# An attention and feed-forward kernel: seven single-bank places in PSUM for all products and turns, and the rounding of inputs on GpSimd

## The chip, the cores and the metric

One core of a Trainium2 chip. The metric is the device time of the program in microseconds (us), the median over runs. Engines are named as in the profile: PE (TensorE, matmuls), PEld (its weight loads), DVE (VectorE), ACT (ScalarE), POOL (GpSimd), SP (SyncE, which here issues every DMA). PSUM has eight banks of 128 x 512 float32.

## The reference, cut to what matters

```python
# cond: x (16, 256, 512), mask (16, 512); 16 heads of 16
Q, K, V = (proj(Wq), proj(Wk), proj(Wv))
att = jnp.einsum('bhqd,bhkd->bhqk', Q, K) * (1.0 / math.sqrt(Dh))
att = att + b[0]
att = att * m + (1.0 - m) * NEG_INF
att = jax.nn.softmax(att, axis=-1)
y = jnp.einsum('bhqk,bhkd->bhqd', att, V)
# ffn: group-wise ternary weights (groups of 64), SwiGLU, RMS norm
gu = jnp.einsum('bsd,hd->bsh', y, ternary_quant(w_gate_up))
h = jax.nn.silu(gate) * up
out = jnp.einsum('bsh,dh->bsd', rms_norm(h), ternary_quant(w_proj))
x = x + out
```

All in float32. The kernel gets near float32 precision by splitting a number in a rounded leading part and a rest (type fp32r) and multiplying the parts.

## The kernel before, in words

The program has two stages. The first (function attention) does the attention of the 16 batches, about 1054 us; the second (feed_forward) does the rest, and the change does not touch it.

Attention works on one batch after another, 32 **units** to a batch, 8 to a **step** (`st`); step st takes the four heads of group st. In every unit (function `step` in the PE part) PE makes two things for two heads each, an odd and an even one, which lie on partitions 64 and up and on partitions 0 and up, so that a pair of matmuls uses the two halves of the array's rows:

- the **max products** (`max_pair`, L772): 128 queries against 512 keys. DVE reduces them to the negated maximum of each query (L580). When a group has all of its maxima, PE turns them (L670), ACT copies them (L479), POOL splits them (L391, L393), and SP writes them with four DMAs (`load_max`, L294) into rows of `qk`, so that the later product subtracts the maximum by itself.
- the **scores** (L732) of the group two steps back, which ACT exponentiates into `probs` (L487). They begin with a wait for those DMAs (`max_in`, at j == 0 of a step).

In every second unit PE also multiplies `probs` by the values (`values`, L783, four matmuls on four column strips, which the trace shows as eight).

Between units stand the **turns** (a table, `turns_of`): of the maxima (at units 0, 8, 16, 24), the four projections qk of the next batch (units 3, 6, 10, 13; L655), the two v projections (21, 27; L664), and four transposes of the result y (20, 23, 25, 26; L674). ACT or DVE copies what a qk turn gives (L453, L570), ACT rounds it (`lead`, L460), POOL subtracts (L386), SP stores both parts in DRAM (L260), and once all four tiles are stored SP loads them, spread over partitions, as the next batch's `qk` (`load_qkx`, L269, L270, L275: 10 DMAs for each of four groups). ACT likewise rounds the input x (`lead_x`, L443), POOL takes the rest (L377).

PSUM: `ring` has three slots of two banks each, handed in turn to max product, scores, max product, ...; `av_ps` is one bank for the values, `misc` one bank for every turn. `slot_free` makes PE wait for the reduction or exponential that last read a slot, `after` for the copy of the turn before:

```python
def ring_slot(par, unit, side):
    place = 2 * NG * UNITS * par + 2 * unit + side
    return (place + (place >= RING_SKIP)) % RING
```

The order on each engine is written out by hand, each engine runs its own in order, and semaphores tie them. Beside all this the kernel quantizes one 16th of the feed-forward weights with each batch (ACT L499, DVE L596 to L609, POOL L403 to L409, at units CAST_AT, SUM_AT, COMPARE_AT). In one batch SP issues in this order: load_max of the last group of the batch before, x, store of tiles 0 and 1, load_max of group 0, store of tiles 2 and 3, load_max of group 1, load_qkx 0 and 1, load_max of group 2, load_qkx 2 and 3, y, three stores and three loads of weights. Batches 1 to 14 stand in a hardware loop, where a wait's value comes from a register and is worked out by register instructions (L92).

Of the kernel before, what the change touches and what calls it, by code (L numbers as in the profile page):

```python
# [25 lines left out]
P = 128  # L26
NB, C, T = 16, 256, 512
NH, DH = 16, 16
GH = 4
# [26 lines left out]
RING = 3  # L56
RING_SKIP = 2 * NG * UNITS + 2 * 28


def ring_slot(par, unit, side):  # L60

    place = 2 * NG * UNITS * par + 2 * unit + side
    return (place + (place >= RING_SKIP)) % RING


def last_user(batch, par, unit, side):

    slot, back, u, p, s = ring_slot(par, unit, side), 0, unit, par, side
    while True:
        if s == 0:  # L70
            s, u, back = 1, u - 1, back + 1
            if u < 0:
                u, p = u + NG * UNITS, 1 - p
        else:
            s = 0
        if isinstance(batch, int):
            at = NG * UNITS * batch + unit - back
            if at < 0:
                return None
            if (s == 1 and at < 2 * UNITS) or (s == 0 and at >= NG * UNITS * NB):  # L80
                continue
        if ring_slot(p, u, s) == slot:
            return s, back
# [13 lines left out]
def attention(nc, x, mask, wq, wk, wv, b, w_gate_up, w_proj, parts_d, bias_d, y_d, wgu_d, wp_d, gu_n, qk_even, gu_in):  # L97
    with ExitStack() as ctx:
# [63 lines left out]
        qk_copied = sem("qk_copied")  # L162
# [43 lines left out]
        def turns_of(first, last):  # L206

            turns = {}
            for st in range(NG):
                if not (first and st == 0):  # L210
                    turns[UNITS * st] = ("max", st - 1)
            if not last:
                turns.update({3: ("qk", 0), 6: ("qk", 1), 10: ("qk", 2), 13: ("qk", 3), 21: ("v", 0), 27: ("v", 1)})
            if not first:
                turns.update({20: ("y", 0), 23: ("y", 1), 25: ("y", 2), 26: ("y", 3)})
            return turns
# [12 lines left out]
        def _(sp):  # L229
# [48 lines left out]
            def load_qkx(batch, par, g):  # L278

                wait(sp, scored, UNITS * (4 * batch - 2 * NG + g + 1), sp_passed)  # L280
                load_side(par, 0, g)
                load_side(par, 1, g)
                load_bias(batch, par, g)
# [27 lines left out]
            def body(batch, half, par, first, last):  # L311
# [7 lines left out]
                if not last:  # L319
                    for i in (0, 1):  # L320
                        store_parts(batch + 1, 1 - par, i)
                load_max(group, par, 0)
                if not last:
                    for i in (2, 3):
                        store_parts(batch + 1, 1 - par, i)
                load_max(group + 1, par, 1)
# [6 lines left out]
                else:  # L333

                    sp.wait_ge(scored, UNITS * group)
# [32 lines left out]
        def _(pool):  # L368
# [5 lines left out]
            def split_x(batch):  # L374
                for k in range(CT):
                    wait(pool, x_lead, CT * batch + k + 1)
                    pool.tensor_tensor(xl[:, k, :], xs[:, k, :], xh[:, k, :], ALU.subtract).then_inc(x_split, 1)  # L377

            def split_qk(batch, i):
                slot = i % 2  # L380
                tile = 4 * batch + i
                wait(pool, qk_copied, tile + 1)

                wait(pool, parts_out[slot], 64 * batch + 32 * (i // 2))
# [30 lines left out]
            def body(batch, half, par, first, last):  # L415
# [8 lines left out]
                split_max(group)  # L424
                if not last:
                    split_qk(batch + 1, 2)
                    split_qk(batch + 1, 3)
                split_max(group + 1)
# [9 lines left out]
        def _(act):  # L438
            def lead_x(batch):
                wait(act, x_in, 16 * batch + 16)  # L440
                wait(act, v_ready, 2 * batch)
                for k in range(CT):
                    act.activation(xh[:, k, :], xs[:, k, :], ACT.Copy).then_inc(x_lead, 1)  # L443

            lead_x(0)
            for i in range(3):
                act.wait_ge(wt_ready, i + 1)
                act.activation(w_h[:, i, :, :], misc[:, :].rearrange("p (k o) -> p k o", k=CT), ACT.Copy).then_inc(wt_lead, 1)

            def copy_q(batch, i):  # L450
                wait(act, qk_ready, 4 * batch + i + 1)
                wait(act, qk_split, 4 * batch + i - 1)
                act.activation(qk_f[:, i % 2, :], misc[:, :], ACT.Copy).then_inc(qk_copied, 1)  # L453

            def lead(batch, i):
                tile = 4 * batch + i
                wait(act, qk_copied, tile + 1)

                wait(act, parts_out[i % 2], 64 * batch + 32 * (i // 2))
                act.activation(parts[:, i % 2, 0, :], qk_f[:, i % 2, :], ACT.Copy).then_inc(lead_done, 1)  # L460

            def copy_v(batch, par, i):
                wait(act, v_ready, 2 * batch + i + 1)
                for k in range(2):
                    act.activation(vx[:, par, 2 * i + k, :, 0:DH],
                                   misc[:, C * k:C * k + C].rearrange("p (h d) -> p h d", d=DH), ACT.Copy).then_inc(v_copied, 1)

            for i in range(4):
                if i < 2:
                    copy_q(0, i)  # L470
                lead(0, i)
            act.wait_ge(v_fill, 2)
            copy_v(0, 0, 0)
            copy_v(0, 0, 1)

            def copy_max(group):
                wait(act, max_turned, group + 1)
                wait(act, max_split, group)
                act.activation(max_f[:, :], misc[0:GH * TT, 0:P], ACT.Copy, scale=1.0 / SHIFT).then_inc(max_copied, 1)  # L479

            def exps(group, j, slot):
                unit = UNITS * group + j
                k, half = j // 2, j % 2
                wait(act, scored, unit + 1)
                if half == 0:
                    wait(act, av_done, TT * (group - 1) + k + 1)
                act.activation(probs[:, k, 2 * half:2 * half + 2, :], ring[slot][:, :, :], ACT.Exp).then_inc(exp_done, 1)  # L487
# [13 lines left out]
            def step(batch, par, st, turns, exp_group, av_group):  # L501
                for j in range(UNITS):
# [4 lines left out]
                    if kind == "max":  # L507
                        copy_max(4 * batch + i)
                    if exp_group is not None:
                        exps(exp_group, j, ring_slot(par, unit, 1))  # L510
                    if kind == "qk":
                        if i < 2:
                            copy_q(batch + 1, i)
                        lead(batch + 1, i)
                    if kind == "v":
                        copy_v(batch + 1, 1 - par, i)
                    if unit == 0 and 3 in turns:
                        lead_x(batch + 1)
                    if turns and unit in CAST_AT:
                        n = CAST_AT.index(unit)  # L520
                        cast_w(batch, n // 3, n % 3)

# [8 lines left out]
            copy_max(4 * NB - 1)  # L531
            for st in range(2):
                step(NB, 0, st, {}, 4 * NB + st - 2, 4 * NB + st - 3)
# [3 lines left out]
        def _(dve):  # L537
# [13 lines left out]
            def rest_of_w(i):  # L551
                dve.wait_ge(wt_lead, i + 1)
                dve.tensor_tensor(w_l[:, i, :, :], misc[:, :].rearrange("p (k o) -> p k o", k=CT), w_h[:, i, :, :],
# [12 lines left out]
            def copy_k(batch, half, par, i):  # L566
# [3 lines left out]
                dve.scalar_tensor_tensor(out=qk_f[:, i % 2, :], in0=misc[:, :], scalar=SCALE, in1=mask_b[:, par, :],  # L570
                                         op0=ALU.mult, op1=ALU.mult).then_inc(qk_copied, 1)

            copy_k(0, 0, 0, 2)
# [611 lines left out]
```

## Time and profile before

| what | us |
|---|---|
| median of three runs (1794.23 to 1795.19) | 1794.36 |
| the profiled execution, its own time | 1795.63 |
| its span, first to last instruction | 1793.8 |
| PE busy | 1581.3 |
| DVE busy | 987.2 |
| ACT busy | 993.9 |
| POOL busy | 606.1 |
| attention: its last DVE instruction starts at | 1053.25 |

The page's line per slice gives the busy share of an engine in tenths for 40 equal slices. The first 23 slices are attention, where PE stands at 8 and DVE at 7; the rest is feed-forward with PE at 9. The granted clock of PE over the span is 0.979.

### The profile page before, as it was taken

What the parts mean: (1) busy time and instruction counts of PE and PEld (TensorE: products, weight loads), DVE (VectorE), ACT (ScalarE), POOL (GpSimd) and SP (SyncE); (2) the same over time, 40 slices, a digit from 0 to 9 for tenths busy, and PEclk for the clock granted to TensorE, in tenths of its full rate; (3) what the DMA queues carried; (4) which work ended last, traced back from release to release, by engine and by line L of the source; (5) the groups of instructions that cost most, each with busy time, mean ns of one, the idle gap of its engine ahead of it and who ended that gap; (6) DMA issues with size and microseconds to landing.
All of it is one profiled execution on the core that took longest, in us unless ns stands there. A gap on an engine that the chain in (4) does not pass through costs nothing. (4 is left out here: it accounts for less than half of the span.)

```text
span 1793.8 us, 27573 instructions
## 1 busy us (share of the span) xinstructions
PE 1581.3 (88%) x8524; PEld 972.0 (54%) x8524; DVE 987.2 (55%) x1197; ACT 993.9 (55%) x1453; POOL 606.1 (34%) x594
## 2 busy tenths in 40 slices
PE   4688888888888888888888779999999999999997
PEld 3333333333333333333333248888888888888886
DVE  1778777877787787778778732232323232323232
ACT  2377777677777777777777673333433333333332
POOL 2334333433443343344333312232323242424221
PEclk9699999999999999999999999999999999999998
DMA  4544344344434443443434331010101010101010
GB/s 138 154 113 144 105 128 149 110 126 128 146 104 131 134 134 101 131 148 113 132 107 128 105 95 47 24 47 24 47 25 47 24 47 25 48 23 47 1 47 24
DMA packets 108240, 159.37 MB, mean 89 GB/s; under 512 B 14576, under 2 KB 46064, under 8 KB 108176
## 3 DMA queue, kind: packets, MB, share of 16 engines
q1 hardware_dynamic: 108176, 158.49, 29.4%
q8 instruction: 43, 0.70, 0.2%
q14 instruction: 21, 0.17, 0.0%
HBM read 100.43 MB, written 56.69 MB: 88 GB/s over the span
## 5 line engine op out<-in xcount | busy, mean ns | idle before, releaser
L580 DVE TENSOR_REDUCE neg_max<-ring 128x2 f32<-128x1024 f32 x512 | 613.1, 1220 | 218.7 <-PE ring L772 218.6
L487 ACT ACTIVATE probs<-ring 128x1024 f32<-128x1024 f32 x512 | 521.6, 1023 | 228.4 <-PE ring L732 226.4
L979 POOL TENSOR_TENSOR ssq<-ssq,sq 128x512 f32<-128x512 f32 x120 | 168.0, 1400 | 451.6 <-ACT sq L1027 451.6
L1055 DVE TENSOR_TENSOR h<-up_ps,silu 128x512 f32<-128x512 f32 x128 | 88.5, 691 | 412.9 <-PE up_ps L1124 344.3
L783 PE MATMUL av_ps<-probs,vx 128*32 128x512 f32 x2048 | 276.6, 612 | 2.0 <-ACT probs L487 2.0
L1025 ACT ACTIVATE hh<-h 128x512 fp32r<-128x512 f32 x128 | 80.9, 632 | 254.2 <-DVE h L1055 254.2
L1124 PE MATMUL gate_ps<-yh,wgu 128*128 128x512 f32 x512 | 199.5, 390 | 1.2 <-POOL power L968 1.2
L1112 PE MATMUL out_ps<-wp,hh 128*128 128x512 f32 x512 | 200.1, 391 | 0.4 <-DVE hl L1059 0.4
L1112 PE MATMUL out_ps<-wp,hl 128*128 128x512 f32 x512 | 199.3, 389 | 0.0
L1124 PE MATMUL gate_ps<-yl,wgu 128*128 128x512 f32 x512 | 199.2, 389 | 0.0
L1124 PE MATMUL up_ps<-yh,wgu 128*128 128x512 f32 x512 | 199.2, 389 | 0.0
L1124 PE MATMUL up_ps<-yl,wgu 128*128 128x512 f32 x512 | 199.2, 389 | 0.0
L386 POOL TENSOR_TENSOR parts<-qk_f,parts 128x512 fp32r<-128x512 f32 x64 | 82.0, 1282 | 342.7 <-ACT parts L460 342.7
L732 PE MATMUL ring<-qk_even 52*128 52x512 f32 x512 | 117.5, 454 | 77.4 <-DVE neg_max L580 76.7
L1019 ACT ACTIVATE silu<-gate_ps 128x512 f32<-128x512 f32 x128 | 76.7, 599 | 195.2 <-PE gate_ps L1124 195.2
L732 PE MATMUL ring<-qk_odd 52*128 52x512 f32 x512 | 114.0, 445 | 69.6 <-DVE neg_max L580 69.0
L772 PE MATMUL ring<-qk_even 50*128 50x512 f32 x512 | 123.6, 485 | 16.1 <-DMA qk_even<-parts_d 15.6
L1059 DVE TENSOR_TENSOR hl<-h,hh 128x512 fp32r<-128x512 f32 x128 | 88.7, 693 | 88.0 <-ACT hh L1025 88.0
L772 PE MATMUL ring<-qk_odd 50*128 50x512 f32 x512 | 120.1, 465 | 1.3 <-DVE neg_max L580 1.3
L732 PEld LDWEIGHTS ring<-qk_even 52*128 52x128 f32 x512 | 49.8, 190 | 124.5 <-DVE neg_max L580 106.8
L732 PEld LDWEIGHTS ring<-qk_odd 52*128 52x128 f32 x512 | 48.3, 186 | 118.2 <-DVE neg_max L580 100.4
L1124 PEld LDWEIGHTS gate_ps<-yh,wgu 128*128 128x128 f32 x512 | 96.1, 188 | 21.9 <-POOL power L968 1.4
(95 smaller groups left out, 2169.2 us busy)
## 6 DMA issues: line engine op xcount, KB each, us to landing
parts_d<-parts SPq DMA_DIRECT2D x128, 256.0 KB
qk_even<-parts_d SPq DMA_DIRECT2D x128, 128.0 KB
qk_odd<-parts_d SPq DMA_DIRECT2D x128, 128.0 KB
xs<-in_x_dram SPq DMA_DIRECT2D x16, 512.0 KB, 3.5
qk_even<-parts_d SPq DMA_DIRECT2D x128, 64.0 KB
wf<-in_L_ffn_w_gate_up_dram SPq DMA_DIRECT2D x32, 256.0 KB, 2.8
qk_odd<-parts_d SPq DMA_DIRECT2D x128, 64.0 KB
y_d<-y_s SPq DMA_DIRECT2D x16, 512.0 KB, 3.0
```

Source lines behind the costliest of these rows:

```text
L386: pool.tensor_tensor(parts[:, slot, 1, :], qk_f[:, slot, :], parts[:, slot, 0, :], ALU.subtract).then_inc(qk_split, 1)
L487: act.activation(probs[:, k, 2 * half:2 * half + 2, :], ring[slot][:, :, :], ACT.Exp).then_inc(exp_done, 1)
L580: dve.tensor_reduce(out=neg_max[:, st_par, :].rearrange("p (o c) -> p c o", o=2)[:, j, :], in_=ring[slot][:, :, :], axis=AX.X, op=ALU.max, ...
L732: last = pe.matmul(ring[slot][:, odd, :], qk[gpar][rows, 1, pair, P * k:P * k + P], qk[gpar][rows, 0, pair, :], start=True, stop=True)
L772: last = pe.matmul(ring[slot][:, odd, :], qk[par][rows, 0, pair, P * q:P * q + P], qk[par][rows, 1, pair, :], start=True, stop=True)
L783: last = pe.matmul(av_ps[32 * h:32 * h + 32, :], vx[:, par, k, GH * g + h, :], probs[:, k, h, :], start=(k == 0), stop=(k == TT - 1), tile ...
L979: pool.tensor_tensor(ssq[:, par, :], ssq[:, par, :], sq[:, f % 2, :], ALU.add).then_inc(ssq_done, 1)
L1025: act.activation(hh[:, f % 2, :], h[:, f % 2, :], ACT.Copy).then_inc(hh_done, 1)
L1055: dve.tensor_tensor(h[:, f % 2, :], up_ps[f % 2][:, :], silu[:, f % 2, :], ALU.mult).then_inc(h_done, 1)
L1059: dve.tensor_tensor(hl[:, f % 2, :], h[:, f % 2, :], hh[:, f % 2, :], ALU.subtract).then_inc(hl_done, 1)
L1112: last = pe.matmul(out_ps[i][:, :], part[:, f % 2, P * i:P * i + P], wp[:, f, :], start=(f == 0 and part is hh), stop=(f == FT - 1 and par ...
L1124: last = pe.matmul(bank[f % 2][:, :], wgu[:, k, col + P * f:col + P * f + P], part[:, par, k, :], start=(k == 0 and part is yh), stop=(k = ...
```

## The change

- `ring` becomes seven places of one bank; `misc` is gone. Max products, scores and turns all take places from it, by a table that is made once (`ring_order`); after five of the turns one place is passed over. In a unit PE's order is now: max product of the even head, scores of the odd, scores of the even, max product of the odd, each in its own place, with its own wait and its own semaphore increment. DVE reduces 128 x 512 at a time, ACT exponentiates 128 x 512 at a time: 64 of each in a batch instead of 32.
- The turns stand at other units: maxima at 1, 10, 18, 24; qk at 5, 7, 9, 17; y at 19, 21, 25, 26; v at 23, 27. Units with an odd number have no product with the values.
- The leading parts of q, k and x are rounded by POOL (tensor_copy ahead of each subtraction) instead of ACT.
- SP's and POOL's order follows: three qk tiles, then the maxima of group 0, then the fourth tile. CAST_AT, SUM_AT and COMPARE_AT have other units, and the limit of a weight tile is computed one max product after its scale.
- Ahead of the loop the weights' transposes and the first projections have places of their own and don't wait for each other's copies.

The diff, cut to its core:

```diff
-RING = 3
-RING_SKIP = 2 * NG * UNITS + 2 * 28
...
+RING = 7
+TURNS = {1: ("max", -1), 5: ("qk", 0), 7: ("qk", 1), 9: ("qk", 2), 10: ("max", 0), 17: ("qk", 3), 18:
+         ("max", 1), 19: ("y", 0), 21: ("y", 1), 23: ("v", 0), 24: ("max", 2), 25: ("y", 2), 26:
+         ("y", 3), 27: ("v", 1)}
+SKIP_AFTER = (5, 7, 9, 17, 23)
+def ring_order():
+    order, place = [], 0
+    for unit in range(NG * UNITS):
+        taken = [("mx", unit, 0), ("sc", unit, 1), ("sc", unit, 0), ("mx", unit, 1)]
+        if unit in TURNS:
+            taken.append(("turn", *TURNS[unit]))
+        for what in taken:
+            order.append((what, place % RING))
+            place += 1
+        place += unit in SKIP_AFTER
...
-        ring = [ctx.enter_context(nc.psum_tensor(f"ring{i}", [P, 2, T], F32)) for i in range(RING)]
+        ring = [ctx.enter_context(nc.psum_tensor(f"ring{i}", [P, T], F32)) for i in range(RING)]
-        misc = ctx.enter_context(nc.psum_tensor("misc", [P, T], F32))
...
-        CAST_AT = [5, 8, 9, 10, 12, 13, 16, 18, 20]
-        SUM_AT = [10, 13, 21]
-        COMPARE_AT = [13, 21, 27]
+        CAST_AT = [0, 3, 4, 7, 9, 14, 17, 20, 21]
+        SUM_AT = [6, 16, 22]
+        COMPARE_AT = [8, 24, 26]
...
             def split_x(batch):
+                wait(pool, x_in, 16 * batch + 16, pool_passed)
+                wait(pool, v_ready, 2 * batch, pool_passed)
                 for k in range(CT):
+                    pool.tensor_copy(xh[:, k, :], xs[:, k, :]).then_inc(x_lead, 1)
...
+                pool.tensor_copy(parts[:, slot, 0, :], qk_f[:, slot, :]).then_inc(lead_done, 1)
                 wait(pool, lead_done, tile + 1)
...
-                act.activation(probs[:, k, 2 * half:2 * half + 2, :], ring[slot][:, :, :], ACT.Exp).then_inc(exp_done, 1)
+                act.activation(probs[:, k, 2 * half + odd, :], bank[:, :], ACT.Exp).then_inc(exp_done, 1)
...
-                dve.tensor_reduce(out=neg_max[:, st_par, :].rearrange("p (o c) -> p c o", o=2)[:, j, :],
-                                  in_=ring[slot][:, :, :], axis=AX.X, op=ALU.max, negate=True).then_inc(max_done, 1)
+                dve.tensor_reduce(out=neg_max[:, par, c:c + 1], in_=bank[:, :], axis=AX.X, op=ALU.max,
+                                  negate=True).then_inc(max_done, 1)
...
                     if with_max:
-                        slot_free(batch, par, UNITS * st + j, 0)
-                        max_pair(par, st, j)
+                        max_bank(batch, par, st, 2 * j)
...
                         for odd in (1, 0):
                             rows = slice(HALF * odd, HALF * odd + ROWS)
+                            bank_free(batch, ("sc", unit, odd))
+                            pe.matmul(ring[BANK["sc", unit, odd]][:, :], qk[gpar][rows, 1, pair, P * k:P * k + P],
+                                      qk[gpar][rows, 0, pair, :], start=True, stop=True).then_inc(scored, 1)
+                    if with_max:
+                        max_bank(batch, par, st, 2 * j + 1)
                     probs_times_v()
```

`bank_free` waits for the last reader of the place: with seven places, that is the one seven places back (six after a place that was passed over). The new functions are short:

```python
def max_bank(batch, par, st, i):
    odd, pair, q = i % 2, GP * st + i // (2 * TT), i // 2 % TT
    rows = slice(HALF * odd, HALF * odd + ROW_MAX)
    what = "mx", UNITS * st + i // 2, odd
    bank_free(batch, what)
    pe.matmul(ring[BANK[what]][:, :], qk[par][rows, 0, pair, P * q:P * q + P],
              qk[par][rows, 1, pair, :], start=True, stop=True).then_inc(max_scored, 1)
```

What the table moves, first on PE, in two units of the hardware loop without a turn. Before (L772 max products, L732 scores, L783 values, L92 register instructions):

```order
L92 REGISTER_ALU
L772 MATMUL ring2<-qk_even_49 128x512 [waits exp_done]
L772 MATMUL ring2<-qk_even_49 128x512
L92 REGISTER_ALU
L732 MATMUL ring0<-qk_odd 128x512 [waits max_done]
L732 MATMUL ring0<-qk_odd 128x512
L92 REGISTER_ALU
L772 MATMUL ring1<-qk_even_49 128x512 [waits exp_done]
L772 MATMUL ring1<-qk_even_49 128x512
L92 REGISTER_ALU
L732 MATMUL ring2<-qk_odd 128x512 [waits max_done]
L732 MATMUL ring2<-qk_odd 128x512
```

The scores wait for the reduction of the max product that stands right ahead of the last one. The same place now (L775 max products, L748 scores, L116 register instructions):

```order
L116 REGISTER_ALU
L775 MATMUL ring6<-qk_even_49 128x512 [waits exp_done]
L116 REGISTER_ALU
L748 MATMUL ring0<-qk_odd 128x512 [waits max_done]
L748 MATMUL ring1<-qk_odd 128x512 [waits max_copied]
L116 ISA
L775 MATMUL ring2<-qk_even_49 128x512 [waits max_done]
L116 ISA
L775 MATMUL ring3<-qk_even_49 128x512 [waits exp_done]
L116 REGISTER_ALU
L748 MATMUL ring4<-qk_odd 128x512 [waits exp_done]
L116 REGISTER_ALU
```

Each matmul has its own wait, and most have a register instruction ahead of them. In the loop's two batches the order has 159 rows of register instructions before and 264 now.

Second, on SP, the head of a batch in the loop. Before (L294 load_max, L260 store of a tile's two parts):

```order
L294 DMA qk_even<-max_p 1x8x128 [waits max_split]
L294 DMA qk_even<-max_p 1x8x128 x3
...
L260 DMA parts_d<-parts 8x16x512 [waits qk_split]
L260 DMA parts_d<-parts 8x16x512
L92 REGISTER_ALU
L260 DMA parts_d<-parts 8x16x512 [waits qk_split]
L260 DMA parts_d<-parts 8x16x512
L92 REGISTER_ALU
L294 DMA qk_odd<-max_p 1x8x128 [waits max_split]
L294 DMA qk_odd<-max_p 1x8x128 x3
```

And now (L315 load_max, L281 store):

```order
L281 DMA parts_d<-parts 8x16x512 [waits qk_split]
L281 DMA parts_d<-parts 8x16x512
L116 REGISTER_ALU
L281 DMA parts_d<-parts 8x16x512 [waits qk_split]
L281 DMA parts_d<-parts 8x16x512
L116 REGISTER_ALU
L281 DMA parts_d<-parts 8x16x512 [waits qk_split]
L281 DMA parts_d<-parts 8x16x512
L116 REGISTER_ALU
L315 DMA qk_odd<-max_p 1x8x128 [waits max_split]
L315 DMA qk_odd<-max_p 1x8x128 x3
```

A third store stands ahead of load_max of group 0; all else on SP keeps its order.

## Rows read from the trace of the kernel before

**Rows 1.** Who waited for whom, whole span: us in total, times, longest.
```profile
DVE neg_max L580 <- PE ring L772: 218.6, 204, 21.9
...
PE ring L732 <- DVE neg_max L580: 145.7, 187, 3.6
...
PE ring L772 <- DMA qk_even<-parts_d: 15.6, 1, 15.6
```

**Rows 2.** Windows, batches 1 to 14: length, busy (x) of PE, PEld, DVE, ACT, POOL, clock, DMA, GB/s.
```profile
107.30:974.70 867.40, 733.47 (x4540) 316.61 (x4536) 667.36 (x756) 628.77 (x855) 336.03 (x364) 0.99 0.42 126
```

**Rows 3.** PE timeline (start, length): turns of maxima opening batches 1 and 15, and the last.
```profile
107.27 0.28 PE L670 MATMUL misc<-ident,neg_max 128*16 128x128 f32 x1
...
974.73 0.28 PE L670 MATMUL misc<-ident,neg_max 128*16 128x128 f32 x1
...
1031.50 0.27 PE L670 MATMUL misc<-ident,neg_max 128*16 128x128 f32 x1 [1.18 <-DVE neg_max L580]
```

**Rows 4.** PE timeline, two units without a turn.
```profile
534.40 0.51 PE L772 MATMUL ring<-qk_odd 50*128 50x512 f32 x2
534.74 0.41 PE L732 MATMUL ring<-qk_odd 52*128 52x512 f32 x2
534.97 0.41 PE L772 MATMUL ring<-qk_odd 50*128 50x512 f32 x2
536.23 0.50 PE L732 MATMUL ring<-qk_odd 52*128 52x512 f32 x2 [0.85 <-DVE neg_max L580]
536.66 1.06 PE L783 MATMUL av_ps<-probs,vx 128*32 128x512 f32 x8
537.65 0.50 PE L772 MATMUL ring<-qk_odd 50*128 50x512 f32 x2
```

**Rows 5.** DVE timeline, instructions that follow without idle time.
```profile
562.08 1.23 DVE L580 TENSOR_REDUCE neg_max<-ring 128x2 f32<-128x1024 f32 x1 [1.90 <-PE ring L772]
563.22 0.68 DVE L570 SCALAR_TENSOR_TENSOR qk_f<-misc,mask_b 128x512 f32<-128x512 f32 x1
563.82 0.16 DVE L601 TENSOR_SCALAR wscale<-wabs 128x8 bf16<-128x8 f32 x1
```

**Rows 6.** ACT timeline: an exponential, then two roundings of x.
```profile
540.21 1.02 ACT L487 ACTIVATE probs<-ring 128x1024 f32<-128x1024 f32 x1 [0.76 <-PE ring L732]
541.13 1.14 ACT L443 ACTIVATE xh<-xs 128x512 fp32r<-128x512 f32 x2
```

**Rows 7.** PE timeline: a y turn, a unit, a v turn, the next unit.
```profile
517.87 0.66 PE L674 MATMUL misc<-ident,av_s 128*128 128x128 f32 x4
518.46 0.50 PE L772 MATMUL ring<-qk_odd 50*128 50x512 f32 x2
...
519.43 0.38 PE L664 MATMUL misc<-w_h,xh 128*128 128x256 f32 x1 [0.23 <-DVE y_s L591]
...
521.04 0.50 PE L772 MATMUL ring<-qk_odd 50*128 50x512 f32 x2
```

**Rows 8.** One line's instructions (L92), 500 to 575 us, on PE's sequencer: ns.
```profile
L92 PEldq ALU_OP  x82: 32/32/32, 501.7 to 573.5; - x82
```

**Rows 9.** Groups of POOL by form: busy us, mean ns.
```profile
L386 POOL TENSOR_TENSOR parts<-qk_f,parts 128x512 fp32r<-128x512 f32 x64 | 82.0, 1282 | 342.7 <-ACT parts L460 342.7
...
L976 POOL COPY ssq<-sq 128x512 f32<-128x512 f32 x8 | 4.9, 613 | 37.0 <-ACT sq L1027 37.0
```

**Rows 10.** SP timeline, DMA issues: start, time from the first to the last issue's end.
```profile
545.17 2.75 SPq L294 DMA_DIRECT2D qk_odd<-max_p  x4
...
578.12 0.34 SPq L269 DMA_DIRECT2D qk_odd<-parts_d  x1
...
582.78 0.32 SPq L269 DMA_DIRECT2D qk_odd<-parts_d  x1
```

**Rows 11.** DMA issues: count, KB each, median us from issue to landing.
```profile
wp_d<-wq SPq DMA_DIRECT2D x16, 128.0 KB, 2.0
...
probs<-in_L_cond_Wq_dram SPq DMA_DIRECT2D x1, 256.0 KB, 3.8
```

More of the change, by code:

```diff
@@ new lines, with happens, last_user @@
+ORDER = ring_order()
+BANK = dict(ORDER)
+def happens(batch, what):
+    if not isinstance(batch, int):
+        return True
+    if what[0] == "mx":
+        return 0 <= batch < NB
+    if what[0] == "sc":
+        return 2 * UNITS <= NG * UNITS * batch + what[1] < NG * UNITS * NB + 2 * UNITS
+    if what[1] == "max":
+        return 0 <= NG * batch + what[2] < NG * NB
+    return 1 <= batch <= NB - 1 if what[1] == "y" else 0 <= batch < NB - 1
+def last_user(batch, what):
+    at = [w for w, _ in ORDER].index(what)
+    while True:
+        at -= 1
+        if at < 0:
+            at, batch = len(ORDER) - 1, batch - 1
+            if isinstance(batch, int) and batch < 0:
+                return None
+        if ORDER[at][1] == BANK[what] and happens(batch, ORDER[at][0]):
+            return batch, ORDER[at][0]
@@ L195, in attention, with bank_of @@
         w_out = sem("w_out")
-        CAST_AT = [5, 8, 9, 10, 12, 13, 16, 18, 20]
-        SUM_AT = [10, 13, 21]
-        COMPARE_AT = [13, 21, 27]
+        CAST_AT = [0, 3, 4, 7, 9, 14, 17, 20, 21]
+        SUM_AT = [6, 16, 22]
+        COMPARE_AT = [8, 24, 26]
         def turns_of(first, last):
[L208 to L216, printed above, removed]
+            batch = 0 if first else NB - 1 if last else 1
+            return {unit: turn for unit, turn in TURNS.items() if happens(batch, ("turn", *turn))}
+        def bank_of(kind, i):
+            return ring[BANK["turn", kind, i]]
         def bodies(eng, body):
@@ L318, in body @@
                     load_x(batch + 2, par)
-                if not last:
-                    for i in (0, 1):
+                for _, (kind, i) in sorted(TURNS.items()):
+                    if kind == "qk" and not last:
                         store_parts(batch + 1, 1 - par, i)
[L322 to L326, printed above, removed]
+                    elif kind == "max" and i in (0, 1):
+                        load_max(group + i, par, i)
                 if not last:
@@ L789, in body @@
                 turns = turns_of(first, last)
[L790 removed]
                 for st in range(NG):
[L792 to L793 removed]
+                    step(batch, half, par, st, turns, not (first and st < 2), not (first and st < 3), True, first)
             bodies(pe, body)
[L796 to L797 removed]
             for st in range(2):
[L799 removed]
+                step(NB, NB // 2, 0, st, {TURN_UNIT["max", -1]: ("max", -1)}, True, True, False)
             for k in range((UNITS - AV_LAG) // 2, TT):
```

262 lines of the change are left out of this document (108 added, 154 removed).

## The prediction, made before the changed kernel was run

> **What bounds the kernel now.** I read the waits first. The largest ones of attention are DVE waiting for max products and PE waiting for DVE's reductions [rows 1]: two engines that wait for each other, so neither is full. The windows agree: over batches 1 to 14 PE is busy 733.5 us of 867.4, DVE 667.4, ACT 628.8, POOL 336.0, the DMA engines 42%, and the granted clock is 0.99 of full speed, thus 2.4 GHz nearly throughout [rows 2]. A batch takes (974.73 - 107.27) / 14 = 61.96 us [rows 3]. The timeline of PE shows the knot: in the two units from 534.40 to 537.65 (3.25 us) max product, scores and max product go out within 0.57 us and a bit, then the next scores stand until 536.23, because their slot is freed only by the reduction of the first max product [rows 4]. Behind them, in PE's own order, stand the values (0.99 us) and the next max product, so DVE has one reduction left and then idles. The wait is 536.23 less the 0.23 us after 534.97, 1.03 us. Without it the two units are **2.22 us** of PE.
>
> What PE could do by itself in a batch is thus 16 x 2.22 = 35.5 us, plus six turns for qk and v at 1.61, four y turns at 0.59 [rows 7] and four maxima at some 0.28 [rows 3]: 9.7 + 2.4 + 1.1, **48.7 us**. (The qk turn streams as many columns as the v turn, so I give it the same.)
>
> **The change, part by part.**
>
> *Seven single places.* The fourth product of a unit now waits for the reduction of the first max product of the unit before, and everything else for what is two units back. When PE is let through, two reductions are still ahead of DVE and a third comes with the product just issued: 3 x 0.60 = 1.8 us of work, more than the values take (0.99) and about a whole qk turn (1.61). The 1.03 us wait of a double unit goes; late next are the engines themselves.
>
> *Halved instructions.* On DVE a 1024-column reduction takes 562.08 to 563.22 = 1.14 us until the next starts, and a 512-column instruction 0.60 [rows 5]. A batch thus has 64 x 0.60 = 38.4 us instead of 32 x 1.14 = 36.5. DVE's other work is 667.4 / 14 - 36.5 = 11.2 us, so DVE holds **49.6 us**. On ACT two 512-column instructions take 1.14 us [rows 6], at most 0.12 more than one of 1024 (1.02); 32 x 0.12 = 3.8 us come, six roundings of 0.57 = 3.4 go, and ACT stays at 628.8 / 14 = 44.9, now some 45.3. Both beside other work.
>
> *Register instructions and increments.* The order shows 264 register rows in the loop for 159, 52 more in a batch. One lasts 32 ns on PE's sequencer [rows 8]: 0 (beside running matmuls) to 1.7 us. I take 0 for the sum, since PE turns out not to be the bound, and keep 1.7 for the range. A pair of matmuls on the two halves of the rows lasts 0.50 us in the trace, as one does [rows 4]; the new order alternates the halves, so I let the overlap stand and price its loss below.
>
> *Rounding on POOL.* Its copy of 128 x 512 takes 613 ns beside 1282 for the subtraction [rows 9]; six more are 3.7 us on an engine with 24 of 62 busy. For a tile the way from copy to store hardly changes: ACT's 0.57 becomes POOL's 0.61.
>
> *Moved turns and SP.* With the knot gone, a batch would be some 50 to 52 us. That is where SP comes in, which issues everything in its own order. I follow the longest chain from the fourth qk turn (unit 17), in us:
> - turn 1.6; one reduction ahead of it in DVE's order and the copy, 0.6 + 0.6, and PE's product before, 0.7: 1.9
> - POOL's copy and subtraction: 0.6 + 1.3 = 1.9
> - two store issues, 0.7 apart, and the landing of 256 KB. This kernel's landings of 128 to 256 KB run from 2.0 to 3.8 [rows 11]; a store of strided rows is nearest to the upper: 4.5
> - load_qkx for four groups: 582.78 - 578.12 = 4.66 each [rows 10]: 18.6
> - between them load_max of group 2: 2.75 [rows 10]
> - y and six weight transfers, seven issues of 0.46 to 0.69: 4.1
> - load_max of group 3: four issues, 0.69 apart, and the least landing, 2.0: 4.1
> - eight handovers between engines at 0.1: 0.8
>
> That is 40.3 us, and what lands is needed at unit 8 of the next batch. PE by itself gets from the turn in 17 to that unit in 37 to 38 us. So **PE stands at unit 8** for the maxima of group 3 (the wait is in front of the scores, and all else of PE is queued behind it). From there a second chain leads to unit 16: unit 8 (2.2), the third qk turn 1.6, copy 1.9, split 1.9, its store's issues 1.3, and only behind them on SP load_max of group 0, 4.1: 13.0, where PE by itself takes 11. Then 2.2 us to the turn in 17, and 0.5 for handovers. The cycle is 40.3 + 13.0 + 2.2 + 0.5 = **56.0 us** for a batch.
>
> *The sum.* 14 batches x (61.96 - 56.0) = -83.4. Batch 15 has no next batch to load for: from 974.73 to 1031.50 it takes 56.8 [rows 3], DVE's 49.6 less the two k copies, and one late load of maxima make 50: -7. In batch 0, which has scores for half of its units only and runs partly at the lower clock, I take half of a steady batch's gain, -3. Ahead of it PE stands 15.6 us for the first load [rows 1]; the first two tiles are ready earlier by the copies that PE no longer waits for, but SP is behind with its stores: -2 (between 0 and -4). The last two steps, where ACT is the bound: 16 x 0.06 to 0.12, +1. Together -94: 1795.6 - 94 = 1701.2 for the profiled execution, whose time is 1.3 above the median shown, so **1700 us**.
>
> **The skill weighed.** The trace shows a pair with a single increment at 0.50 us, as long as one matmul [rows 4]. The Trainium skill, "TensorE: Matmul & The Clock Gate", section "The cost: per-tile semaphore tail", speaks against what is done here: increments of packed matmuls are written one after another, about 26 ns each, and one on the last matmul is enough. By it, 64 more in a batch are an estimated 1.7 us on PE, which the forecast hides under SP's chain and which in the first rival would make PE, not DVE, the fuller engine; no row here has two increments in a pair.
>
> **The rivals.**
> 1. *SP keeps up* (landings nearer 2.0, handovers shorter; at 4 us less in the cycle SP no longer decides). Then the fuller engines do, DVE 49.6 and PE 48.7 to 50.4, and since turns of 1.6 us and y copies on DVE don't fall evenly, 52. For it: half of the 4 us lie in landings that I took from the upper row. Against: 41 us of issues are unavoidable, and the late ones all lie behind the fourth tile. 14 x 9.96 = 139, and 11 for the rest: 1644.
> 2. *The shared ring passes on late copies.* In `misc` a late copy stopped only the next turn, now it stops PE six or seven places later, 1.5 units or 2.5 us. A qk copy waits for the split of the tile two before, this one on POOL for a store to land: if that wait, 1 to 2 us, comes at three turns of a batch on top of the chain, a batch takes 60: 14 x 2 + 10 = 38 less, 1757. For it: the third tile's store slot is free only 4.5 us after the first one's issue.
> 3. *Slower: the halves no longer overlap*, as a wait, a register instruction and an increment stand between any two products. Four matmuls one after another are 4 x 0.23 = 0.92 us for 0.57; 32 x 0.35 = 11.2, and 1.7 for registers, put PE at 61.6 without any wait; with turns unevenly placed and the maxima still late at two places, 64.5. That is 14 x 2.5 = +36, 1830. It decides from a unit that costs 0.4 us more. Against it: a register instruction (32 ns) fits into the 200 ns of a matmul, and pairs need not start together to overlap.
> 4. *It doesn't do what it says*: PE still stops at each unit for DVE. The depth is only 1.75 units, but it was 1.5 of which half an instruction of 1.22 us was unusable. 1790.
>
> **Chances.** Forecast (54 to 58 us a batch) 0.50, rival 1 0.23, rival 2 0.18, rival 3 0.06, rival 4 0.03. The range reaches from rival 1 to rival 2, 1640 to 1758, and leaves out the last two and the tails. A measurement here can tell about 0.2%, 3.6 us. Faster 0.92, same 0.02, slower 0.06.
>
> **What the profile after would show.** Right: a batch of about 56 us between turns; the wait of scores for reductions gone to a tenth; new waits of scores for a DMA from max_p at units 8 and 16, 2 to 3 us each; SP nearly without idle time; DVE busy near 50 of 56. Wrong at the first step if PE still waits for DVE in plain units; wrong in the chain if no wait for max_p appears (rival 1), if PE waits for q, k or v copies (rival 2), or if two matmuls of a unit start 0.2 us apart without a wait between them (rival 3).

## The result, and the profile after

The changed kernel takes **1954.4 us** (median of 4 runs, 1950.14 to 1957.22) beside 1794.8 of the kernel before: a ratio of 1.089 (95% interval 1.086 to 1.091). The prediction said 1700 us, in a range of 1640 to 1758, and gave slower a chance of 0.06. It is wrong in sign and in size, and none of its rivals is what happened.

The profiled execution took 1957.2 us, with a span of 1955.4. The waits, whole span (us in total, times, longest), in answer to [rows 1]:

```profile
DVE neg_max L591 <- PE ring L775: 397.8, 220, 33.7
...
ACT wb L510 <- DMA wf<-in_L_ffn_w_proj_dram: 225.5, 16, 38.7
...
PE ring L775 <- ACT probs L498: 188.6, 16, 14.0
...
PE ring L775 <- DMA qk_even<-parts_d: 31.2, 1, 31.2
PE ring L748 <- DMA qk_even<-max_p: 17.9, 8, 2.7
PE ring L748 <- DMA qk_odd<-max_p: 15.5, 8, 2.2
```

L775 are the max products, L748 the scores, L591 the reductions, L498 the exponentials, L510 the casts of weights. PE's wait for reductions, 145.7 us in the scores before, is down to 7.0 in all (5.4 in L775, 1.6 in L748), as forecast, and the waits for `max_p` that the prediction announced are there. But two lines are new and larger: ScalarE waits for the weights `wf`, once a batch, and PE waits for ScalarE, once a batch, 11.4 to 14.0 us at a time.

The windows of batches 1 to 14 and of the place of that wait (length; busy of PE, PEld, DVE, ACT, POOL; granted clock; DMA share; GB/s), beside [rows 2]:

```profile
113.50:1124.50 1011.00, 792.07 (x4539) 364.44 (x4537) 680.97 (x1205) 607.23 (x1218) 392.98 (x447) 0.87 0.37 108
```

```profile
552.40:563.70 11.30, 0.00 (x0) 0.00 (x0) 0.00 (x0) 1.15 (x3) 0.00 (x0) 0.60 0.71 220
563.80:568.00 4.20, 4.20 (x18) 1.88 (x19) 1.65 (x3) 2.92 (x7) 0.73 (x2) 0.50 0.00 1
568.80:574.00 5.20, 5.20 (x33) 2.23 (x34) 4.01 (x8) 4.31 (x9) 0.00 (x0) 1.00 0.47 152
```

A batch takes 1011.0 / 14 = 72.2 us (turn of maxima to the same turn, as in [rows 3]; it stands in unit 1 now) where it took 61.96. For 11.3 us of it TensorE, VectorE and GpSimd do nothing at all. Then TensorE works at half clock (0.50, thus 1.2 GHz) for over 4 us, and from 568.8 on the row shows 2.4 GHz again. The sum: 14 x (72.2 - 61.96) = 144 us, 6 before the first of these turns (113.5 for 107.3), 13 in batch 15 (1124.48 to 1194.14 for 974.73 to 1031.50): 163, and the profiled executions differ by 162.

Three timelines of one place show who waits for whom (start, length, instructions, idle time before them). PE, with a turn of maxima ahead:

```profile
552.07 0.27 PE L680 MATMUL ring<-ident,neg_max 128*16 128x128 f32 x1 [1.33 <-ACT probs L498]
563.72 0.79 PE L775 MATMUL ring<-qk_odd 50*128 50x512 f32 x1 [11.38 <-ACT probs L498]
...
564.95 1.93 PE L785 MATMUL av_ps<-probs,vx 128*32 128x512 f32 x8
```

ACT:

```profile
562.55 0.63 ACT L510 ACTIVATE wb<-wf 128x512 bf16<-128x512 f32 x1 [10.62 <-DMA wf<-in_L_ffn_w_proj_dram]
563.09 1.55 ACT L498 ACTIVATE probs<-ring 128x512 f32<-128x512 f32 x3
```

And SP, behind the last loads of q and k, with the store of y (L363), the stores (L366, L367) and loads (L264, L265) of weights, and the load of maxima of group 3 (L315):

```profile
555.80 0.44 SPq L363 DMA_DIRECT2D y_d<-y_s  x1
556.58 1.20 SPq L366 DMA_DIRECT2D wgu_d<-wq  x2
557.94 0.33 SPq L367 DMA_DIRECT2D wp_d<-wq  x1
558.38 0.93 SPq L264 DMA_DIRECT2D wf<-in_L_ffn_w_gate_up_dram  x2
559.49 0.33 SPq L265 DMA_DIRECT2D wf<-in_L_ffn_w_proj_dram  x1
566.01 2.75 SPq L315 DMA_DIRECT2D qk_even<-max_p  x4
```

Read from below: the loads of the next weights are the last of all that SP issues for a batch, and the last of them lands some 3 us after its issue. ScalarE needs them in unit 0, because the first number of CAST_AT is 0 now and was 5. Its cast stands ahead of the exponentials of the units that follow, so these wait too, no place of the ring comes free, and PE, which can run less than two units ahead, stops. The values take 1.93 us at half clock, where eight take 1.06 in [rows 4].

### The profile page after: what moved, and what is told of

Its sections match the earlier page's. It is cut to its first block and busy times, and to the rows that moved or that the text cites. A ratio compares the mean times of both kernels' runs of the same rounds, so it can differ in the third digit from the quotient of the medians.

```text
span 1955.4 us, 30214 instructions
## 1 busy us (share of the span) xinstructions
PE 1648.8 (84%) x8524; PEld 1021.5 (52%) x8524; DVE 1002.5 (51%) x1709; ACT 967.5 (49%) x1869; POOL 672.3 (34%) x690
## 5 line engine op out<-in xcount | busy, mean ns | idle before, releaser
L591 DVE TENSOR_REDUCE neg_max<-ring 128x1 f32<-128x512 f32 x1024 | 654.9, 684 | 400.4 <-PE ring L775 397.8
L498 ACT ACTIVATE probs<-ring 128x512 f32<-128x512 f32 x1024 | 563.1, 598 | 233.6 <-PE ring L748 224.9
L775 PE MATMUL ring<-qk_even 50*128 50x512 f32 x512 | 206.5, 494 | 132.7 <-ACT probs L498 92.8
L775 PE MATMUL ring<-qk_odd 50*128 50x512 f32 x512 | 209.6, 484 | 97.9 <-ACT probs L498 95.8
L775 PEld LDWEIGHTS ring<-qk_even 50*128 50x128 f32 x512 | 89.4, 206 | 261.3 <-ACT probs L498 155.6
L775 PEld LDWEIGHTS ring<-qk_odd 50*128 50x128 f32 x512 | 91.2, 202 | 231.3 <-ACT probs L498 161.1
L748 PE MATMUL ring<-qk_even 52*128 52x512 f32 x512 | 190.8, 490 | 19.2 <-DMA qk_even<-max_p 17.9
L748 PE MATMUL ring<-qk_odd 52*128 52x512 f32 x512 | 182.4, 475 | 20.0 <-DMA qk_odd<-max_p 15.5
L408 POOL CAST parts<-qk_f 128x512 fp32r<-128x512 f32 x64 | 44.1, 690 | 421.2 <-DVE qk_f L579 221.1
L510 ACT ACTIVATE wb<-wf 128x512 bf16<-128x512 f32 x48 | 30.0, 625 | 225.5 <-DMA wf<-in_L_ffn_w_proj_dram 225.5
```

Source lines behind the costliest of these rows:

```text
L498: act.activation(probs[:, k, 2 * half + odd, :], bank[:, :], ACT.Exp).then_inc(exp_done, 1)
L591: dve.tensor_reduce(out=neg_max[:, par, c:c + 1], in_=bank[:, :], axis=AX.X, op=ALU.max, negate=True).then_inc(max_done, 1)
L748: pe.matmul(ring[BANK["sc", unit, odd]][:, :], qk[gpar][rows, 1, pair, P * k:P * k + P], qk[gpar][rows, 0, pair, :], start=True, stop=True ...
L775: pe.matmul(ring[BANK[what]][:, :], qk[par][rows, 0, pair, P * q:P * q + P], qk[par][rows, 1, pair, :], start=True, stop=True).then_inc(ma ...
```

## The experiments

The theory: the loss is the cast in unit 0, which waits for SP's last loads. The rivals: the new order costs it by itself (ring, halves, turns), or the rounding on GpSimd does.

**e1: the casts late.** The changed kernel with other numbers in the three tables of the weight work:

```diff
-        CAST_AT = [0, 3, 4, 7, 9, 14, 17, 20, 21]
-        SUM_AT = [6, 16, 22]
-        COMPARE_AT = [8, 24, 26]
+        CAST_AT = [9, 10, 11, 12, 13, 14, 17, 20, 21]
+        SUM_AT = [12, 16, 22]
+        COMPARE_AT = [14, 24, 26]
```

> The change with the first six casts of weights moved from units 0, 3, 4, 7, 9, 14 to 9 to 14 (sum of the first tile at 12, its comparison at 14); all else as in the change. Theory: the loss is ACT's first cast, which at unit 0 waits for weights that SP issues last of all, and stops ACT's exponentials, the ring and PE for 11 to 14 us of each batch. Then ACT's wait for wf (225 us) goes below 20 us, a batch falls from 71.7 us to 56 to 58, the time to 1700 to 1730, and PE's half-clock stretches inside the batches go with it. Rival A: PE's lower clock comes from the change's denser bursts and not from the stall: the clock stays near 0.90 and the time above 1880. Rival B: the chain of q and k tiles through GpSimd is what is late: the time stays above 1850 and PE waits for q, k or parts.

Measured: 1778.1 us (1773.1 to 1785.1), a ratio of 0.990 (0.987 to 0.993) to the kernel before: 176 us come back by numbers in tables alone. A batch takes 60.3 us (110.74 to 954.52, 14 batches), and ScalarE's wait for `wf` is gone. The places that the prediction named are what is left: 28 waits of PE for `max_p` in the whole span, most of them of 1.8 to 2.7 us. PE, unit 16 of one batch and unit 8 of the next:

```profile
505.00 0.90 PE L748 MATMUL ring<-qk_odd 52*128 52x512 f32 x2 [2.38 <-DMA qk_odd<-max_p]
...
551.13 0.64 PE L748 MATMUL ring<-qk_odd 52*128 52x512 f32 x2 [2.04 <-DMA qk_odd<-max_p]
```

The windows ahead of the first of them, behind it, and later (columns as above):

```profile
498.00:502.60 4.60, 4.28 (x29) 1.58 (x21) 4.60 (x10) 4.60 (x10) 1.35 (x3) 1.00 0.42 122
505.00:511.00 6.00, 6.00 (x19) 2.70 (x20) 2.73 (x6) 2.69 (x5) 0.00 (x0) 0.50 0.00 0
512.00:518.00 6.00, 6.00 (x43) 2.46 (x43) 5.66 (x11) 5.29 (x11) 3.90 (x6) 1.00 0.08 10
```

The wait has a price behind it: 19 matmuls in 6.0 us at half clock, 43 in the same time at full. The result lies 48 us above the upper end of what I expected, since I had reckoned with the waits and not with what the clock does after them.

**e3: one number in the kernel before.** Its first cast goes from unit 5 to unit 0, nothing else:

```diff
-        CAST_AT = [5, 8, 9, 10, 12, 13, 16, 18, 20]
+        CAST_AT = [0, 8, 9, 10, 12, 13, 16, 18, 20]
```

> The kernel before with its first cast of weights at unit 0 instead of 5, nothing else. Theory: weights are issued 2 to 4 us after unit 0 there and land some 3 us later, so ACT stands 5 to 6 us in each of 15 batches, less what the old waits of PE hide: 1840 to 1880. Rival (a late cast matters only with the shared ring of seven places): within 10 us of 1794.

Measured: 1892.7 us (one run), 97 us slower than the kernel before. Its waits, whole span:

```profile
ACT wb L499 <- DMA wf<-in_L_ffn_w_proj_dram: 98.6, 16, 22.3
...
PE ring L772 <- ACT probs L487: 67.4, 15, 5.3
```

The same two lines appear in a kernel that has nothing else of the change. This number alone makes a kernel slower by 5%; it costs less than in the changed kernel, where a wait is 12.5 us (225.5 less the longest, over 15) and here 5.1 (98.6 less the longest, over 15).

**e9: the first cast in unit 2**, one number in the changed kernel:

```diff
-        CAST_AT = [0, 3, 4, 7, 9, 14, 17, 20, 21]
+        CAST_AT = [2, 3, 4, 7, 9, 14, 17, 20, 21]
```

> This is the changed kernel with one number of the cast table changed: ScalarE's first weight cast stands in unit 2, not unit 0. Theory (ScalarE waits for the weight loads that SyncE issues last in a batch): the loads land when they did, so the wait shrinks by what ScalarE does in between, units 0 and 1, one double unit of 2.9 us and up to 4.4 us with unit 2's projection; the wait of 10.6 us becomes some 6 to 8 us, TensorE's idle stretch shrinks by as much, and 14 batches give back 14 x (3 to 4.5) = 42 to 63 us: 1890 to 1912 us where the changed kernel has 1954. Rival (the cost comes from the order of casts on ScalarE or from their number close together, not from the load): casts in units 2, 3 and 4 now stand closer, and the time is at or above 1950 us.

Measured: 1916.7 us (one run), 38 less; the expected gain began at 42. ScalarE, two batches in a row:

```profile
546.75 0.63 ACT L510 ACTIVATE wb<-wf 128x512 bf16<-128x512 f32 x1 [9.04 <-DMA wf<-in_L_ffn_w_proj_dram]
...
616.08 0.63 ACT L510 ACTIVATE wb<-wf 128x512 bf16<-128x512 f32 x1 [11.19 <-DMA wf<-in_L_ffn_w_proj_dram]
```

And its sum in the waits of the whole span:

```profile
ACT wb L510 <- DMA wf<-in_L_ffn_w_proj_dram: 192.6, 16, 39.6
```

Without the longest, in the first batch, a wait is (192.6 - 39.6) / 15 = 10.2 us; in the changed kernel it is (225.5 - 38.7) / 15 = 12.5, not the 10.6 of the one batch that I had reckoned from. So 2.3 us a batch are gone, where 3 to 4.5 were expected. The direction is the theory's. Some of what is missing lies in the landing: from the issue of the last weight load to ScalarE's cast 3.4 and 3.7 us pass here (543.34 to 546.75, 612.40 to 616.08), and 3.1 in the changed kernel (559.49 to 562.55). The rest isn't traced.

**e2: the loads early.** The other end of the same chain: SP loads the next weights ahead of the loads of q and k for group 2, behind a wait for the last cast of this batch.

```diff
+                    wait(sp, w_cast, 9 * batch + 9, sp_passed)
+                    load_w(batch + 1)
...
-                if not last:
-                    load_w(batch + 1)
```

> The change with its casts where they are, but SP issues the next batch's three weight loads ahead of load_qkx 2, as soon as the casts of this batch are done. Theory: the cast at unit 0 finds its data, ACT's wait for wf goes below 20 us, the time is 1700 to 1740. Rival: not the place of the load but the cast's own work at unit 0 (three casts in the first five units, ACT as the bound) costs: the time stays above 1850.

Measured: 1800.8 us (1790.5 to 1808.2), a ratio of 1.003 (1.0005 to 1.005): 154 us of the loss gone with the casts left where the change put them, though not the 214 and more that were expected. Its waits, whole span:

```profile
ACT wb L510 <- DMA wf<-in_L_ffn_w_proj_dram: 67.0, 13, 38.8
...
PE ring L775 <- ACT probs L498: 30.4, 17, 3.3
...
PE ring L748 <- DMA qk_even<-max_p: 21.2, 11, 2.7
```

Without the longest, in the first batch, 12 waits of (67.0 - 38.8) / 12 = 2.4 us for `wf` are left, and waits for `max_p` of 21.2 / 11 = 1.9 us on the mean. The expectation had the wait for `wf` below 20 us in all; it is 28.2 behind the first batch.

**e5: rounding back on ScalarE.** e1 with the leading parts of x, q and k rounded by ScalarE, as in the kernel before:

```diff
-                    pool.tensor_copy(xh[:, k, :], xs[:, k, :]).then_inc(x_lead, 1)
...
-                pool.tensor_copy(parts[:, slot, 0, :], qk_f[:, slot, :]).then_inc(lead_done, 1)
...
+                    act.activation(xh[:, k, :], xs[:, k, :], ACT.Copy).then_inc(x_lead, 1)
...
+                act.activation(parts[:, i % 2, 0, :], qk_f[:, i % 2, :], ACT.Copy).then_inc(lead_done, 1)
```

> e1 with the rounding of x, q and k back on ACT, as before the change. Theory (rounding on GpSimd is nearly neutral, ACT has room): within 10 us of e1. Rival: the move to GpSimd relieves ACT at the turns or delays the tiles: more than 15 us off e1, either way.

Measured: 1778.3 us (1767.4 to 1782.1), e1's 1778.1. This part of the change makes no difference that can be told here.

**e4: the turns of before.** e1 with the turns at the units where they stood, and GpSimd's split of the maxima between the q and k tiles:

```diff
-TURNS = {1: ("max", -1), 5: ("qk", 0), 7: ("qk", 1), 9: ("qk", 2), 10: ("max", 0), 17: ("qk", 3), 18:
-         ("max", 1), 19: ("y", 0), 21: ("y", 1), 23: ("v", 0), 24: ("max", 2), 25: ("y", 2), 26:
-         ("y", 3), 27: ("v", 1)}
-SKIP_AFTER = (5, 7, 9, 17, 23)
+TURNS = {0: ("max", -1), 3: ("qk", 0), 6: ("qk", 1), 8: ("max", 0), 10: ("qk", 2), 13: ("qk", 3), 16: ("max", 1),
+         20: ("y", 0), 21: ("v", 0), 23: ("y", 1), 24: ("max", 2), 25: ("y", 2), 26: ("y", 3), 27: ("v", 1)}
+SKIP_AFTER = (3, 6, 10, 13, 21)
```

> This is e1_casts_late with the turns put back at the units they have in the kernel before (maxima in units 0, 8, 16, 24; q and k tiles in 3, 6, 10, 13; y in 20, 23, 25, 26; v in 21, 27) and the split of the maxima on GpSimd between the q and k tiles as before. Theory (SyncE's chain of copies and loads starts too late for the maxima of units 8 and 16): the last q and k turn is 4 units earlier, so the chain starts some 8 us earlier, the waits of PE for maxima at units 8 and 16 (2.0 to 2.4 us each in e1, each with 3.4 to 6.8 us at half clock behind it) shrink or go, and a batch takes 54 to 57 us where e1 has 60.3; total 1680 to 1720 us. Rival (the places of the turns matter for themselves: a turn in a unit that also has value products keeps VectorE waiting): the total is at or above e1's 1778 us, with VectorE's waits on PE grown by over 1 us a batch.

Measured: 1786.5 us (1782.2 to 1790.8), a ratio of 0.996 (0.995 to 0.997), 8 us above e1. PE, with turns of maxima in unit 8 at 486.69 and in unit 16 at 502.30:

```profile
485.04 0.60 PE L744 MATMUL ring<-qk_even 52*128 52x512 f32 x2 [0.87 <-DMA qk_even<-max_p]
486.69 0.28 PE L676 MATMUL ring<-ident,neg_max 128*16 128x128 f32 x1
...
493.06 0.58 PE L744 MATMUL ring<-qk_even 52*128 52x512 f32 x2 [0.91 <-DVE qk_f L575]
...
500.89 0.49 PE L771 MATMUL ring<-qk_odd 50*128 50x512 f32 x1 [0.84 <-DVE neg_max L587]
502.30 0.28 PE L676 MATMUL ring<-ident,neg_max 128*16 128x128 f32 x1
...
544.23 0.93 PE L744 MATMUL ring<-qk_odd 52*128 52x512 f32 x2 [2.32 <-DMA qk_odd<-max_p]
```

The wait in unit 16 is gone and the one in unit 8 is not (0.87, then 2.32 in the next batch). In place of the one that is gone PE waits for a copy of q or k and for reductions behind it, 0.9 us each. The rival had the total right and the reason wrong: VectorE's wait for max products is 217.0 us over the span, less than the 228.2 of e1.

**e6: the maxima ahead of the weights.** e1 with SP storing and loading the weights behind the load of maxima of group 3 (at the head of the next batch), and casts, sums and comparisons later to suit:

```diff
+                    store_w(batch - 1)
+                    load_w(batch)
...
-                if not last:
-                    load_w(batch + 1)
```

> This is e1_casts_late with SyncE storing and loading the weights after the load of the maxima of group 3 and not before it; the weight casts of ScalarE stand in units 12 to 22. Theory (the unit 8 wait is SyncE's weight work standing ahead of the load of maxima): the wait for maxima at unit 8 goes, with the half-clock stretch behind it, the one at unit 16 stays, a batch takes 2 to 3 us less than e1's 60.3, total 1735 to 1750 us. Rival (the load of maxima is late by the chain of y, q and k copies ahead of it, whatever the weights do): wait at unit 8 stays over 1 us and the total is within 10 us of e1's 1778.

Measured: 1813.2 us (1803.2 to 1814.9), a ratio of 1.008 (1.005 to 1.011), 35 us above e1. This missed both theory and rival. PE in unit 16, then GpSimd ahead of it, then SP:

```profile
457.37 0.90 PE L752 MATMUL ring<-qk_even 52*128 52x512 f32 x2 [6.86 <-DMA qk_even<-max_p]
```

```profile
449.10 0.61 POOL L412 CAST parts<-qk_f 128x512 fp32r<-128x512 f32 x1 [6.87 <-DMA parts_d<-parts]
```

```profile
438.97 0.33 SPq L265 DMA_DIRECT2D wf<-in_L_ffn_w_proj_dram  x1
...
440.94 11.40 SPq L281 DMA_DIRECT2D parts_d<-parts  x6
452.47 3.29 SPq L315 DMA_DIRECT2D qk_even<-max_p  x4
```

In unit 8 nothing waits any more, as expected. But the weights now stand ahead of the stores of q's and k's parts. GpSimd has two places for parts and stood 6.87 us for a store, the maxima of group 0 come behind it in its order and their load behind that on SP, so unit 16 waits 6.86 us where it waited 2.38 (2.1 to 6.9 over the batches).

Only a part of this is SP's order. GpSimd had the first tile ready at 438.26 and SP issued its store at 440.94, 2.7 us later; but the store then took some 8 us to land, until 449.10. The loads of x and of the mask just ahead of it also land later than in e1, with medians of 4.9 and 5.0 us from issue for 3.3 and 3.5. Moved to this place, the weights thus seem to slow the transfers beside them too. No run here separates the two.

**e8: both.** e4 and e6 together: the turns 4 units earlier give SP the time that e6 lacks.

> e4_turns_of_before and e6_max_first together: turns at the units of before, weights behind the maxima on SyncE. Theory: neither unit 8 nor unit 16 waits for maxima, TensorE keeps the full clock through the batch, a batch takes 52 to 56 us, total 1660 to 1700 us, faster than both kernels by over 4%. Rival (the engines' own work sets the batch, not the waits for maxima): the total is within 1% of the kernel before.

Measured: **1737.9 us** (1737.5 to 1739.6), a ratio of **0.968** (0.966 to 0.970) to the kernel before, and 1737.9 / 1954.4 = 0.889 of the changed one's time, which was taken in another set of runs. Windows, batches 1 to 14:

```profile
111.90:925.00 813.10, 766.76 (x4541) 356.49 (x4537) 672.47 (x1205) 607.77 (x1219) 392.20 (x447) 0.99 0.45 134
```

The clock is back at 0.99, and of PE's waits for `max_p` two are left in the whole span, of 0.6 and 0.2 us; the batch takes 813.10 / 14 = 58.1 us, batch 15 takes 50.4 (924.99 to 975.34). The two edits lose 8 and 35 us alone and gain 40 together: e6 needs the time on SP that e4's earlier turns give it. The theory is right in the waits and wrong in the size, since with all of these waits gone a batch has 58.1 us and not 52 to 56. What fills it is in the next section. Eight of the 14 batches take 56.9 to 57.0 us; the other six, every second one, take 58.2 to 61.6. These begin with PE waiting 1.0 to 1.4 us for an exponential, and in three of them TensorE goes on at half clock for some microseconds. e8 gains 14 x 3.9 = 54 us in the loop and 6 in batch 15, and gives 5 back before the first turn of batch 1 (111.9 for 107.3).

## Why the prediction was wrong

**The step that failed** is "Moved turns and SP". It followed SP's chain to the load of maxima of group 3, needed at unit 8. The chain's length was nearly right. From the fourth qk turn to that landing 40.3 us were forecast, and where only this chain stops PE, in e1, it is 42.0 (509.16 to the end of the wait at 551.13). Up to the last weight load 36.2 were forecast (40.3 less 4.1 for the load of maxima behind it); in the changed kernel the turn begins at 522.65 and that load's issue ends at 559.82, 37.2 us later. The weights land 3 us after it, at 562.55. But I had counted the six weight transfers only as issues that delay the maxima, and never asked who needs what they bring. It is ScalarE, in unit 0, eight units ahead of where I let the chain end. The number was in the diff, and the part on the change named CAST_AT; the prediction doesn't mention it. e1, e2, e3 and e9 show it from four sides: need it later, load it earlier, do the same to the kernel before, need it a little later. The start of the chain, PE in unit 17 of the changed kernel, then of e1:

```profile
522.65 0.79 PE L665 MATMUL ring<-xh,w_h 128*128 128x512 f32 x1
```

```profile
509.16 0.79 PE L665 MATMUL ring<-xh,w_h 128*128 128x512 f32 x1
```

e1 also gives the sizes. Of the 254 us between the forecast of 1700 and the result, 176 go with the late casts and 78 stay. Of these some 60 (14 x 4.3) lie in the loop, 8 in batch 15 and 8 ahead of the loop.

**Not reckoned with: the clock.** PE stands 11.4 to 14.0 us for ScalarE and goes on at half speed; in turn e1's wait at unit 8, and the half clock behind it, fall away, and a batch has 11.9 us over e1's (72.2 - 60.3). In e1 the clock is why waits of some 2 us weigh more than their length.

Point by point:

- *The knot goes*: right for the wait of 1.03 us in every double unit (145.7 us over the span before, 7.0 now), though a small rest of it stands, as the next rows show. *PE then needs 2.22 us for two units, 48.7 a batch*: wrong in size. A double unit without a turn takes 2.70 us, not 2.22 (3.25 before). PE in e1, one such pair, from 531.50 to 534.21:

```profile
531.50 0.50 PE L775 MATMUL ring<-qk_odd 50*128 50x512 f32 x1
531.50 0.73 PE L748 MATMUL ring<-qk_odd 52*128 52x512 f32 x2
531.84 0.62 PE L775 MATMUL ring<-qk_odd 50*128 50x512 f32 x2
532.17 0.58 PE L748 MATMUL ring<-qk_odd 52*128 52x512 f32 x2
532.78 0.50 PE L775 MATMUL ring<-qk_odd 50*128 50x512 f32 x1
533.22 1.06 PE L785 MATMUL av_ps<-probs,vx 128*32 128x512 f32 x8
534.21 0.49 PE L775 MATMUL ring<-qk_odd 50*128 50x512 f32 x1
```

  and VectorE beside it:

```profile
532.04 2.48 DVE L591 TENSOR_REDUCE neg_max<-ring 128x1 f32<-128x512 f32 x4 [0.38 <-PE ring L775]
534.74 1.89 DVE L591 TENSOR_REDUCE neg_max<-ring 128x1 f32<-128x512 f32 x3 [0.22 <-PE ring L775]
```

  Here VectorE is the fullest engine: four reductions follow each other some 0.60 us apart, and a hole of 0.22 follows. PE's last max product of the pair, at 532.78, had its weight load stand 0.35 us for a reduction, and the values come behind it. My own 0.60 [rows 5] makes 2.40 for four, more than PE's 2.22. I had summed each engine over a whole batch, found DVE 49.6 and PE 48.7, and took a batch without SP's chain for little more than the larger. But units without a turn go nearly at VectorE's pace, and those with a projection leave VectorE idle. From one group of value products to the next, e8 takes 3.9 to 4.5 us in four of the six double units with a projection. In the other two it takes 5.0 and 5.1, and there PE stands some 0.7 and 0.9 us for the copy of the q or k turn before. So neither engine's sum is reached: e8 has 58.1 a batch with PE busy for 766.8 / 14 = 54.8 and VectorE for 48.0. That the values' 0.99 us causes the hole, I only argue.
- *Halved instructions*: right. VectorE is busy 48.0 to 48.6 us a batch for 49.6 forecast, ScalarE 43.4 for 45.3.
- *Registers at nothing, halves that go on overlapping*: right, and rival 3 falls. At 531.50 a max product and scores start together, and the next pair 0.34 us later.
- *Rounding on GpSimd neutral*: right (e5).
- *SP's chain makes PE stand at units 8 and 16*: right in both places in e1, mostly 1.8 to 2.7 us each. A cycle of 56.0 was forecast, e1 has 60.3. In the batch shown the first chain takes 42.0 for 40.3, and from the end of the wait in unit 8 (551.13) to that in unit 16 (567.02) it is 15.9 for 13.0, with TensorE's granted clock at 0.75 on the mean over the first 6.8 us of it.
- *Before the loop -2, batch 0 -3*: wrong in sign. PE's 31.2 us ahead of the first load in place of 15.6 [rows 1] is no loss, since the load is in at 51.1 in the one and 51.2 in the other; PE had just finished its projections earlier. But the first batches give 3 to 6 us away (turn at 110.7 in e1, 111.9 in e8 and 113.5 after, 107.3 before). I haven't traced which part. *Batch 15 in 50*: 57.7 in e1, 50.4 in e8, thus right once the late loads are gone.
- *Rival 2, a shared ring passes on late copies*: hardly in the changed kernel or e1, but in e4 and e8, where q and k turns stand closer; e8 has 14 waits of up to 0.9 us for each of the two copying engines, one of each in a batch.

The prediction also weighed what the increments of the new order would cost on PE. The Trainium skill, "TensorE: Matmul & The Clock Gate", section "The cost: per-tile semaphore tail", says that increments of packed matmuls are written one after another, at about 26 ns each. As a delay of the next pair on PE, the trace doesn't show it: two matmuls with an increment each (531.50 above) let the next pair start after 0.34 us, and the pair with one increment in [rows 4] did so after 0.34 as well, from 534.40 to 534.74. How much later such an increment reaches the engine that waits for it, no run here shows.

## What to carry to other kernels

When a queue gets later or a batch gets faster, list everything that the queue delivers, and for each the first instruction that needs it and what is queued behind that; a chain ends at its earliest need, not at the one that was critical before. A table of places that looks like housekeeping (a cast of weights for later) can stop the kernel, since the waiting instruction blocks its engine's queue. And compare engines stretch by stretch: where one is full in plain units and another in the rest, the larger of the two sums over the batch is not the time.

## What the hardware showed that was not expected

The granted clock falls behind short waits of TensorE too. Behind 2.38 us of idle time (e1, 502.6 to 505.0) it was 0.50 for 6.0 us and more, behind 11.4 us it was 0.50 again, and in that wait itself 0.60 on the mean. The kernel before has some 125 waits of 0.8 to 1.1 us in its loop and a clock of 0.99 there. Between them the length alone does not tell. In e4 a wait of 1.23 us (at 472.77) had the full clock behind it, and in e8 one of 1.04 us, at 458.18, had not (rows of both, e4 first):

```profile
472.80:480.00 7.20, 7.20 (x42) 3.42 (x42) 5.01 (x8) 5.99 (x13) 1.34 (x3) 1.00 0.82 235
```

```profile
459.40:466.00 6.60, 6.60 (x23) 3.02 (x22) 2.48 (x4) 2.95 (x6) 0.45 (x1) 0.50 0.63 194
```

It is not the place in the program either. At the same unit of another batch of e8, PE waited 1.13 us (until 343.00), longer than the 1.04, and the clock from 344 to 350 was 1.00. What decides, these runs leave open.
